# Chunk attention in a four-layer network: past-chunk sums from a table, scores in row halves, row sums from the value matmul

## The chip, the cores and the metric

One Trainium2 chip, one of its cores. The metric is device time in microseconds for one execution of the whole program (four network layers in one launch). Engines are called as in the profile: PE (TensorE matmul), PEld (its weight load), DVE (VectorE), ACT (ScalarE), POOL (GpSimd), SP (SyncE, which here issues DMAs).

## The reference

The network is: a long-convolution layer, a mixture of experts, the chunk attention, and a two-deep windowed attention with a gated feed-forward part, each with a residual and a layer norm. Only the third is changed. On 4096 tokens of width 256, with 16 heads of 16 and chunks of 64 tokens:

```python
qkv = (x @ W_qkv).reshape(B, N, 3, H, D) ...
attn = softmax(where(causal, q @ k.T * SCALE, -65000))   # inside a chunk
out_local = attn @ v
cum_k = cumsum of k.mean over chunks, shifted by one chunk   # chunks before this one
cum_v = cumsum of v.mean over chunks, shifted by one chunk
cross = sigmoid(q . cum_k * SCALE)                       # one number per token and head
out = (out_local + cross * cum_v * 0.5) @ W_out
x = layernorm(x + out)
```

## The kernel before, in words

Everything is float32. Each stage is a block in which the five engines have one instruction list each, written out by hand; the order inside an engine is the order of its list, and engines meet only at semaphores (`wait(engine, count, tile)`). Stages are separated by a barrier. `combine` (expert outputs summed, then layer norm, line 2419 on) writes the rows that `chunk_attention` (line 964 on) reads back from DRAM, and the first window stage follows.

`chunk_attention` goes through 32 tiles of 128 tokens, two chunks a tile. Each engine runs `tile(t)` once per tile, in pairs of a loop. Per tile:

- PE turns x (`turn_x`, L1324), projects q and k transposed into `ps_f` (`project`, L1332) and v into `ps_v` (`project_v`, L1340). v is computed once per chunk with the chunk's tokens standing twice among the columns of the stationary operand (`xT_twice`), so that every value row is there in both halves of the partitions.
- DVE spreads k over heads (`spread_k`, L1219): `kx` holds, for each half `n` of the width, 8 heads x 64 keys, with zeros outside the head's own 16 rows; it then sums k per chunk (L1225). POOL keeps a running k sum and running v sum from tile to tile (`running_k`, `running_v`) and masks v into pairs of heads (`v_pairs`, L1109).
- PE scores (`score`, L1369): per half and chunk one matmul of 128 rows, 64 columns of q and 512 columns of `kx`. DVE adds the mask, takes the maximum, subtracts it (L1255, L1259, L1261), ACT takes exp (L1183), DVE sums it (`sum_probs`, L1267). PE turns the probabilities (L1392), ACT copies them (L1188), PE multiplies by `v_pairs` (`values`, L1402).
- PE makes the gate arguments (`gate_args`, L1380) and the past value sums (`cumulated`, L1411 and L1412). DVE makes the gate, scales both parts and adds them (`gates`, `local_part`, `cross_part`, `both_parts`: L1274 to L1294).
- One tile later PE turns and projects the output (L1348, L1354), DVE adds the residual and takes statistics (`statistics`, L1232 to L1239), POOL raises to the power -0.5 (`row_factor`, L1126), DVE normalises (`normalise`, L1244) and SP stores.

DVE's list is `mask_and_shift(t)`, `statistics(t-1)`, `sum_probs(t)`, `normalise(t-1)`, `spread_k(t+1)`, `gates`, `local_part`, `cross_part`, `both_parts(t)`. PE's is `score(t)`, `gate_args(t)`, `turn_o(t-1)`, `turn_x(t+1)`, `project_out(t-1)`, `project(t+1)`, `project_v(t+1)`, `turn_probs(t)`, `values(t)`, `cumulated(t)`.

Of the kernel before, what the change touches and what calls it, by code (L numbers as in the profile page):

```python
# [10 lines left out]
ALU = mybir.AluOpType  # L11
ACT = mybir.ActivationFunctionType
# [948 lines left out]
C_SCALE = C_DIM ** -0.5  # L961


def chunk_attention(nc, x_in, x_out, w_qkv_dram, w_out_dram, ident_dram, causal_dram, head_mask_dram, cum_dram,
                    pair_dram, pads, prefetch=None):

    with ExitStack() as stack:
# [5 lines left out]
        head_mask = s.sbuf("head_mask", [P, 2, HH])  # L973
        cum_w = s.sbuf("cum_w", [P, 2, P])
        pair_mask = s.sbuf("pair_mask", [P, 2, C_DIM])
        zero = s.sbuf("zero", [P, KT])
# [3 lines left out]
        xT = s.sbuf("xT", [P, KT, P])  # L980
        xT_twice = s.sbuf("xT_twice", [P, KT, CH, 2, CHUNK])
        qT = s.sbuf("qT", [P, KT, P])
        kx = s.sbuf("kx", [P, KT, CH, HH, CHUNK])
        k_sum = s.sbuf("k_sum", [P, KT, CH])
        k_cum = s.sbuf("k_cum", [P, CH + 1, KT])
        k_mean = s.sbuf("k_mean", [P, KT, CH, HH])
        v = [s.sbuf(f"v{u}", [P, CH, DIM]) for u in (0, 1)]
        v_pairs = [s.sbuf(f"v_pairs{u}", [P, CH, HH, 2, C_DIM]) for u in (0, 1)]
        v_sum = [s.sbuf(f"v_sum{u}", [P, DIM]) for u in (0, 1)]
        v_add = s.sbuf("v_add", [P, DIM])  # L990
# [3 lines left out]
        total = s.sbuf("total", [P, C_HEADS])  # L994
        inv_total = s.sbuf("inv_total", [P, C_HEADS])
        cross_e = s.sbuf("cross_e", [P, C_HEADS])
# [17 lines left out]
        ps_v = s.psum("ps_v", [P, CH, DIM])  # L1014
        ps_s = s.psum("ps_s", [P, KT, HH, CHUNK])
        ps_c = s.psum("ps_c", [P, PSUM_F32])
        ps_o = s.psum("ps_o", [P, PSUM_F32])

# [4 lines left out]
        y_stored = [s.sem(f"y_stored{u}") for u in (0, 1)]  # L1023
        c = lambda name, n=1: s.count(name, n)
        xT_ps, xT_sb, qk_ps, qT_sb, v_ps, v_sb = c("xT_ps"), c("xT_sb", 2), c("qk_ps"), c("qT_sb"), c("v_ps"), c("v_sb")
        kx_done, ksum_done, kcum_done, kmean_done = c("kx_done", KT), c("ksum_done"), c("kcum_done", 3), c("kmean_done")
        pairs_done, vadd_done, vsum_done = c("pairs_done"), c("vadd_done"), c("vsum_done")
        s_ps, z_ps, added, max_done, shifted = c("s_ps"), c("z_ps"), c("added"), c("max_done"), c("shifted")
        exp_done, cross_exp, sum_done, inv_done = c("exp_done"), c("cross_exp"), c("sum_done"), c("inv_done")
        cross_plus, cross_done = c("cross_plus"), c("cross_done")  # L1030
        pT_ps, pT_sb, pv_ps, cumv_ps = c("pT_ps", 2), c("pT_sb", 2), c("pv_ps"), c("cumv_ps")
        local_done, crossed, o_done, oT_ps, oT_sb = c("local_done"), c("crossed"), c("o_done"), c("oT_ps"), c("oT_sb")
        y_ps, res_done, stats_done, mean_done = c("y_ps"), c("res_done"), c("stats_done"), c("mean_done")
        eps_done, rstd_done, y_done = c("eps_done"), c("rstd_done"), c("y_done")

        with nc.Block() as block:

            @block.sync
            def _(sp):
# [3 lines left out]
                def load_res(t, u):  # L1043
                    sp.dma_start(x_res[u][:, :], x_in[bass.ds(t * P + 1, P), :]).then_inc(res_loaded[u], DMA)

                for u in (0, 1):
                    sp.sem_inc(y_stored[u], DMA)
                    load(u, u)
                for dst, src in ((ident[:, :], ident_dram), (causal[:, :], causal_dram),
                                 (head_mask[:, :, :], head_mask_dram), (cum_w[:, :, :], cum_dram), (pair_mask[:, :, :], pair_dram),  # L1050
                                 (w_qkv[:, :, :], w_qkv_dram.rearrange("(k p) n -> p k n", p=P)),
                                 (w_out[:, :, :], w_out_dram.rearrange("(k p) n -> p k n", p=P))):
                    sp.dma_start(dst, src).then_inc(in_sem, DMA)

                for u in (0, 1):
                    load_res(u, u)
# [7 lines left out]
                with sp.Fori(0, TILES // 2 - 1) as i:  # L1064
                    for u in (0, 1):
                        wait(sp, xT_ps, i * 2 + u)
                        load(i * 2 + u + 2, u)
                        store(i * 2 + u, u)
                        load_res(i * 2 + u + 2, u)
# [6 lines left out]
            def _(pool):  # L1076
                for q in (kcum_done, kmean_done, pairs_done, vadd_done, vsum_done, rstd_done):
                    q.prime(pool)
                pool.memset(minus_half[:, :], -0.5).then_inc(consts_set, 1)
                pool.memset(k_cum[:, :, :], 0.0).then_inc(consts_set, 1)  # L1080
                pool.memset(zero[:, :], 0.0).then_inc(consts_set, 1)
                for pad in pads:
                    pool.memset(pad, 0.0).then_inc(consts_set, 1)
                for u in (0, 1):
                    pool.memset(v_sum[u][:, :], 0.0).then_inc(consts_set, 1)
                pool.wait_ge(consts_set, 7)
                pool.wait_ge(in_sem, 7 * DMA)

                def running_k(t):

                    wait(pool, kmean_done, t - 1)
                    pool.tensor_tensor(k_cum[:, 0, :], k_cum[:, CH, :], zero[:, :], ALU.add).then_inc(kcum_done.sem, 1)
                    wait(pool, ksum_done, t)
                    wait(pool, kcum_done, t, 1)
                    for n in range(CH):
                        pool.tensor_tensor(k_cum[:, n + 1, :], k_cum[:, n, :], k_sum[:, :, n], ALU.add)\
                            .then_inc(kcum_done.sem, 1)
                        wait(pool, kcum_done, t, n + 2)
                    wait(pool, z_ps, t - 1)
                    pool.tensor_tensor(k_mean[:, :, :, :],  # L1100
                                       k_cum[:, 0:CH, :].rearrange("p c k -> p k c").unsqueeze(3)
                                       .to_broadcast([P, KT, CH, HH]),
                                       head_mask[:, 1:2, :].unsqueeze(1).to_broadcast([P, KT, CH, HH]), ALU.mult)\
                        .then_inc(kmean_done.sem, 1)

                def running_v(t, u):
                    wait(pool, v_sb, t)
                    wait(pool, pv_ps, t - 2)
                    pool.tensor_tensor(v_pairs[u][:, :, :, :, :].rearrange("p c n j d -> p (c n) j d"),  # L1109
                                       v[u][:, :, :].rearrange("p c (n j d) -> p (c n) j d", j=2, d=C_DIM),  # L1110
                                       pair_mask[:, :, :].unsqueeze(1).to_broadcast([P, CH * HH, 2, C_DIM]), ALU.mult)\
                        .then_inc(pairs_done.sem, 1)
                    wait(pool, vsum_done, t - 1)
                    pool.tensor_tensor(v_add[:, :], v[u][:, 0, :], v[u][:, 1, :], ALU.add).then_inc(vadd_done.sem, 1)
                    wait(pool, vadd_done, t)
                    wait(pool, cumv_ps, t - 1)
                    pool.tensor_tensor(v_sum[1 - u][:, :], v_sum[u][:, :], v_add[:, :], ALU.add)\
                        .then_inc(vsum_done.sem, 1)

                running_k(0)  # L1120
                running_v(0, 0)

# [4 lines left out]

                def tile(t, u, i, more):
                    if not first(t):
                        row_factor(t - 1)  # L1130
                    if more:
                        running_k(t + 1)
                    if more:
                        running_v(t + 1, 1 - u)

                tile_pairs(pool, TILES // 2, tile)
                row_factor(TILES - 1)

            @block.scalar
            def _(act):  # L1140
                for q in (xT_sb, qT_sb, v_sb, exp_done, cross_exp, pT_sb, oT_sb):
                    q.prime(act)

                def turned_x(t):
                    wait(act, xT_ps, t)
                    wait(act, v_ps, t - 1)
                    act.copy(xT[:, :, :], ps_T[:, 0, 0:KT, :]).then_inc(xT_sb.sem, 1)
                    for k in range(KT):
                        last_copy = act.copy(xT_twice[:, k, :, :, :],
                                             ps_T[:, 0, k, :].rearrange("p (c t) -> p c t", c=CH).unsqueeze(2)  # L1150
                                             .to_broadcast([P, CH, 2, CHUNK]))
                    last_copy.then_inc(xT_sb.sem, 1)
# [6 lines left out]
                def keep_v(t, u):  # L1159
                    wait(act, v_ps, t)  # L1160
                    wait(act, cumv_ps, t - 2)
                    wait(act, vadd_done, t - 2)
                    act.copy(v[u][:, :, :], ps_v[:, :, :]).then_inc(v_sb.sem, 1)
# [6 lines left out]
                turned_x(0)  # L1170
                keep_q(0)
                keep_v(0, 0)

                def gate_exp(t):
# [15 lines left out]
                def tile(t, u, i, more):  # L1190
                    gate_exp(t)
                    if not first(t):
                        turned_o(t - 1)
# [1478 lines left out]
```

## Time and profile before

| | us |
|---|---|
| median of 3 runs (3181.62 to 3185.7) | 3183.85 |
| profiled execution: its own time | 3180.22 |
| profiled execution: span on the core | 3178.4 |

A profile is one execution. Its span runs from the first to the last instruction, and its own time is 1.8 us longer. A timeline line gives the start, the length, the engine, the source line and the operation with its operands; several like ones in a row are merged, with their count. "PEclk" is the granted clock of TensorE, 1.00 being the higher of its two levels (2.4 GHz; the lower is 1.2 GHz).

### The profile page before, as it was taken

What the parts mean: (1) busy time and instruction counts of PE and PEld (TensorE: products, weight loads), DVE (VectorE), ACT (ScalarE), POOL (GpSimd) and SP (SyncE); (2) the same over time, 40 slices, a digit from 0 to 9 for tenths busy, and PEclk for the clock granted to TensorE, in tenths of its full rate; (3) what the DMA queues carried; (4) which work ended last, traced back from release to release, by engine and by line L of the source; (5) the groups of instructions that cost most, each with busy time, mean ns of one, the idle gap of its engine ahead of it and who ended that gap; (6) DMA issues with size and microseconds to landing.
All of it is one profiled execution on the core that took longest, in us unless ns stands there. A gap on an engine that the chain in (4) does not pass through costs nothing. (4 is left out here: it accounts for less than half of the span.)

```text
span 3178.4 us, 60888 instructions
## 1 busy us (share of the span) xinstructions
PE 2724.4 (86%) x20008; PEld 1964.7 (62%) x20009; DVE 1694.6 (53%) x4449; ACT 1127.2 (35%) x2610; POOL 670.1 (21%) x682
## 2 busy tenths in 40 slices
PE   4877776899999829999799999969989999996998
PEld 1446666899999716666455555545645555553655
DVE  4765455111111169999677777733327777773343
ACT  1650031222222233333265555521116555552111
POOL 0000030222222103333222222210112222221211
PEclk9989985899999969999799999989999999998999
DMA  2117633455555451111211111111121111111121
GB/s 57 33 53 231 205 107 116 163 181 181 181 181 181 149 180 36 32 33 35 66 51 54 54 54 54 50 63 50 42 71 44 54 54 53 53 53 56 49 68 37
DMA packets 232306, 275.37 MB, mean 87 GB/s; under 512 B 20842, under 2 KB 206467, under 8 KB 232070
## 3 DMA queue, kind: packets, MB, share of 16 engines
q1 hardware_dynamic: 208380, 236.13, 23.5%
q10 hardware_dynamic: 16906, 18.88, 2.0%
q0 software_dynamic: 6912, 18.88, 1.9%
q8 instruction: 72, 1.18, 0.1%
q14 instruction: 36, 0.29, 0.0%
HBM read 233.29 MB, written 40.54 MB: 86 GB/s over the span
## 5 line engine op out<-in xcount | busy, mean ns | idle before, releaser
L272 POOL TENSOR_TENSOR win_inv_norm<-win_norm,win_minus_half 128x8 f32<-128x8 f32 x128 | 236.0, 1862 | 727.7 <-DVE win_norm L395 727.7
L310 ACT ACTIVATE win_probs<-win_masked,win_bias,win_inv_norm 128x256 f32<-128x256 f32 x512 | 303.0, 595 | 90.7 <-DVE win_bias L424 90.7
L2384 PEld LDWEIGHTS expert_ps_h<-expert_xT,first_high 128*128 128x128 f32 x2304 | 270.4, 193 | 5.5 <-issue 1.9
L2384 PE MATMUL expert_ps_h<-expert_xT,first_high 128*128 128x128 f32 x2304 | 271.0, 276 | 1.3 <-DVE expert_xT L2348 0.7
L2403 PE MATMUL expert_ps_y<-first_low,expert_hT 128*128 x1152 | 260.4, 379 | 0.0
L418 DVE CUSTOM_DVE_ANT_0 win_masked<-win_ps_s,win_mask 128x256 f32<-128x256 f32 x512 | 196.4, 421 | 119.8 <-issue 96.9
L495 PE MATMUL win_ps_qk<-last_w_qkv,win_hT 128*128 128x512 f32 x512 | 253.9, 620 | 1.4 <-issue 1.4
L2403 PEld LDWEIGHTS expert_ps_y<-first_low,expert_hT 128*128 128x128 f32 x1152 | 213.3, 190 | 26.1
L2336 ACT ACTIVATE expert_hT<-expert_ps_h 128x512 f32<-128x512 f32 x144 | 86.1, 598 | 282.9 <-PE expert_ps_h L2384 282.9
L950 PE MATMUL ffn_ps_y<-last_w_down,ffn_hidden 128*128 128x256 f32 x768 | 174.4, 381 | 5.5 <-DVE ffn_hidden L885 5.5
L940 PE MATMUL ffn_ps_a<-ffn_hT,last_w_up 128*128 128x512 f32 (+1 forms) x384 | 177.8, 592 | 0.0
L885 DVE SCALAR_TENSOR_TENSOR ffn_hidden<-ffn_ps_a,ffn_bias_up,ffn_act_g 128x512 f32<-128x512 f32 x96 | 71.8, 748 | 181.1 <-ACT ffn_act_g L820 181.1
L2348 DVE COPY expert_xT<-expert_ps_x 128x256 f32<-128x256 f32 x72 | 30.6, 425 | 254.8 <-PE expert_ps_x L2373 254.8
L950 PEld LDWEIGHTS ffn_ps_y<-last_w_down,ffn_hidden 128*128 128x128 f32 x768 | 143.7, 190 | 36.6 <-DVE ffn_hidden L885 11.1
L550 PE MATMUL win_ps_T<-win_ident,win_probs 128*128 128x128 f32 x1024 | 159.7, 279 | 0.0
L535 PE MATMUL win_ps_s<-win_kT,win_qT 64*128 64x256 f32 x1024 | 147.9, 408 | 11.5 <-DVE win_top L418 10.7
L940 PE MATMUL ffn_ps_g<-ffn_hT,last_w_up 128*128 128x512 f32 x320 | 153.4, 602 | 3.6 <-ACT ffn_hT L805 3.6
L317 ACT COPY win_pT<-win_ps_T 128x512 f32<-128x512 f32 x256 | 148.2, 579 | 21.7 <-PE win_ps_T L550 21.6
L820 ACT ACTIVATE ffn_act_g<-ffn_ps_g,ffn_bias_up 128x512 f32<-128x512 f32 x80 | 55.0, 687 | 284.3 <-PE ffn_ps_a L940 284.3
L550 PEld LDWEIGHTS win_ps_T<-win_ident,win_probs 128*128 128x128 f32 x1024 | 116.2, 141 | 59.5 <-issue 46.6
L2313 POOL DMA_INDIRECT out_rows<-expert_y,first_choice_of x72 | 71.1, 988 | 360.8 <-DVE expert_y L2359 360.8
L2359 DVE COPY expert_y<-expert_ps_y 128x256 f32<-128x256 f32 x72 | 30.6, 425 | 217.8 <-PE expert_ps_y L2403 217.8
(266 smaller groups left out, 5182.5 us busy)
## 6 DMA issues: line engine op xcount, KB each, us to landing
first_high<-expert_up SPq DMA_DIRECT2D x72, 1024.0 KB, 5.0
first_low<-taps_by_start SPq DMA_DIRECT2D x32, 576.0 KB, 5.0
first_low<-taps_by_start ACTq DMA_DIRECT2D x32, 576.0 KB, 4.8
win_inv_wide<-inv_rows SPq DMA_DIRECT2D x128, 128.0 KB, 3.0
first_low<-expert_down SPq DMA_DIRECT2D x8, 1024.0 KB
first_low<-out_rows SPq DMA_DIRECT2D x16, 512.0 KB, 8.7
win_rot<-rotary SPq DMA_DIRECT2D x64, 128.0 KB, 2.2
inner<-win_y SPq DMA_DIRECT2D x64, 128.0 KB, 1.7
```

Source lines behind the costliest of these rows:

```text
L272: pool.tensor_tensor(inv_norm[u][:, a, :], norm2[:, a, :], minus_half[:, :], ALU.pow)\
L310: act.activation(probs[:, p % 2, j, :], masked[:, p % 2, j, :], ACT.Exp, bias=bias[:, p, j:j + 1], scale=inv_norm[u][:, 0, h:h + 1], accum ...
L317: act.copy(pT[:, p, :, :], ps_T[:, p % 2, :, :]).then_inc(pT_sb.sem, 1)
L418: dve.tensor_tensor_reduce(out=masked[:, p % 2, j, :], in0=ps_s[:, j, p % 2, :], in1=mask[:, which, :, :].rearrange("p a k -> p (a k)"), s ...
L495: mm = pe.matmul(ps_qk[:, a, :], hT[u][:, k, :], w_qkv[:, k, a * INNER:(a + 1) * INNER], start=(k == 0), stop=(k == KT - 1))
L535: mm = pe.matmul(ps_s[:, j, p % 2, :], qT[half, p, :], kT[half, p, :, :].rearrange("d a k -> d (a k)"), start=True, stop=True)
L550: mm = pe.transpose(ps_T[:, p % 2, n, :], probs[:, p % 2, n // 2, (n % 2) * P:(n % 2 + 1) * P], ident[:, :])
L940: mm = pe.matmul(bank[0:m, f % 2, :], w_up[:, k, cols:cols + m], hT[:, k, :], start=(k == 0), stop=(k == KT - 1))
L950: mm = pe.matmul(ps_y[:, b, (n % 2) * DIM:(n % 2 + 1) * DIM], hidden[:, f, n * P:(n + 1) * P], w_down[:, f, :], start=(f == 0), stop=(f == ...
L2336: act.activation(hT[u][:, 4 * n:4 * n + 4, :], ps_h[:, u, n, :].rearrange("p (f t) -> p f t", f=4), ACT.Gelu)\
L2384: mm = pe.matmul(ps_h[:, u, n, f * P:(f + 1) * P], w_up[u][:, k, cols], xT[u][:, k, :], start=(k == 0), stop=(k == KT - 1))
L2403: mm = pe.matmul(ps_y[:, u, 0:DIM], hT[u][:, f, :], w_down[:, bass.ds((expert * FT + f) * DIM, DIM)], start=(f == 0), stop=(f == FT - 1))
```

## The change

- `combine` gets a PE part: 32 matmuls that sum x over all chunks before each chunk, into a table `prefix` of 64 rows, stored to DRAM. At the start `chunk_attention` loads it, turns it and multiplies by the k and v columns of `W_qkv`: `cum_k` stays on the chip, `cum_v` goes to DRAM. The running sums of POOL, DVE's k sum and PE's `cumulated` go. SP loads for each tile its two rows of `cum_v`, each spread over 64 partitions (`before_v`).
- `score` uses half the rows at a time: `kx` is 4 heads wide instead of 8, and each matmul has 64 rows, 64 columns of q, 256 columns of `kx`.
- `v_pairs` gets two extra columns of ones per pair of heads, so that `values` gives the probability sums too; `sum_probs` goes.
- v is projected once (`xT_twice` goes) and ACT copies it into `v_pairs` with four copies of 64 partitions x 128 (`keep_v`); POOL's masking goes.
- The order: PE projects and scores tile t+1 inside tile t, DVE finishes the outputs of t-1 and normalises t-2.

```diff
@@ sp
+                def load_before(t, u):
+                    wait(sp, crossed, t - 2)
+                    for ch in range(CH):
+                        sp.dma_start(before_v[u][ch * CHUNK:(ch + 1) * CHUNK, :],
+                                     cum_v_dram[bass.ds(t * CH + ch, 1), :].to_broadcast([CHUNK, DIM]))
...
+                    load(t + 2, u)
+                    load_before(t, u)
+                    load_res(t, u)
+                        store(t - 2, u)
@@ pool
+                        before_k(t + 1, 1 - u)
+                        row_factor(t - 2)
@@ act
+                    for ch in range(CH):
+                        for j in (0, 1):
+                            rows = slice(j * CHUNK, (j + 1) * CHUNK)
+                            mm = act.copy(v_pairs[u][rows, ch, :, j * C_DIM:(j + 1) * C_DIM],
...
+                        turned_o(t - 2)
+                    keep_v(t, u)
+                        keep_q(t + 1)
+                    score_exp(t)
+                        turned_x(t + 2, u)
+                    turned_probs(t, 0)
+                    turned_probs(t, 1)
+                        gate_exp(t + 1, 1 - u)
@@ dve
-                    dve.reduce_sum(k_sum[:, :, :].rearrange("p k c -> p (k c)"),
-                    dve.reduce_sum(total[:, :], probs[:, :, :], axis=AX_X).then_inc(sum_done.sem, 1)
+                    dve.reciprocal(inv_total[:, :].rearrange("p (n j) -> p n j", j=2), by_pair[:, :, 2 * C_DIM:PAIR])\
...
                     mask_and_shift(t)
+                        spread_k(t + 1)
+                        factors(t - 1, 1 - u)
+                        outputs(t - 1, 1 - u, i + u - 1)
+                        statistics(t - 2, u, i - 1)
+                        both_parts(t - 1)
+                        normalise(t - 2, u, i - 1)
@@ pe
+                def score(t):
+                    for n, j in ((0, 0), (0, 1), (1, 0), (1, 1)):
+                        rows = slice(j * CHUNK, (j + 1) * CHUNK)
+                        for ch in range(CH):
+                            q = slice(ch * CHUNK, (ch + 1) * CHUNK)
+                            mm = pe.matmul(ps_s[q, j, n * HALF:(n + 1) * HALF, :].rearrange("p h k -> p (h k)"), qT[rows, n, q],
+                                           kx[rows, n, ch, :, :].rearrange("p h k -> p (h k)"), start=True, stop=True)
...
+                        turn_o(t - 2)
+                        project(t + 1, 1 - u)
+                        project_out(t - 2)
+                        turn_x(t + 2, u, i + 1)
+                        project_v(t + 1, 1 - u)
                     turn_probs(t, 0, more)
                     turn_probs(t, 1, more)
+                        score(t + 1)
+                    values(t, u)
+                        gate_args(t + 1, 1 - u)
@@ combine, pe
+                for t in range(TILES):
+                    pe.wait_ge(y_done, t + 1)
+                    start = CHUNKS - 2 - CH * t
+                    mm = pe.matmul(ps_prefix[:, 0:DIM], after[:, start:start + CHUNKS], x_all[:, t, :],
```

## Rows read from the trace of the kernel before

**Rows 1.** Busy time by stretch: core, stretch, length, engines, granted clock, DMA.

```profile
1160.00:1180.00 20.00, 8.31 (x44) 6.04 (x44) 3.11 (x4) 3.35 (x7) 3.24 (x13) 0.64 0.60 203
...
1179.58:1539.93 360.35, 325.05 (x2852) 246.37 (x2848) 347.98 (x583) 132.15 (x310) 129.21 (x249) 1.00 0.11 33
```

**Rows 2.** Instructions of one tile: min/median/max ns, first and last start.

```profile
L1255 DVE TENSOR_TENSOR chunk_scores<-chunk_ps_s,chunk_causal x32: 1208/1210/1225, 1179.6 to 1539.9; 128x1024 f32<-128x1024 f32 x32
```

**Rows 3.** Timeline of one tile, DVE and one POOL instruction.

```profile
1300.51 1.22 DVE L1267 TENSOR_REDUCE chunk_total<-chunk_probs 128x16 f32<-128x1024 f32 x1
1301.77 0.25 DVE L1269 RECIPROCAL chunk_inv_total<-chunk_total 128x16 f32<-128x16 f32 x1
...
1302.18 2.35 DVE L1219 TENSOR_TENSOR chunk_kx<-chunk_ps_f,chunk_head_mask 128x1024 f32<-128x1024 f32 x2
...
1304.45 0.41 DVE L1225 TENSOR_REDUCE chunk_k_sum<-chunk_ps_f 128x4 f32<-128x256 f32 x1
1304.78 0.16 DVE L1274 TENSOR_SCALAR chunk_cross_d<-chunk_cross_e 128x16 f32<-128x16 f32 x1
...
1305.77 1.27 POOL L1109 TENSOR_TENSOR chunk_v_pairs<-chunk_v,chunk_pair_mask 128x512 f32<-128x512 f32 x1
1305.92 1.40 DVE L1294 TENSOR_TENSOR chunk_o<-chunk_o_local,chunk_o_cross 128x256 f32<-128x256 f32 x1
1307.24 1.21 DVE L1255 TENSOR_TENSOR chunk_scores<-chunk_ps_s,chunk_causal 128x1024 f32<-128x1024 f32 x1
```

**Rows 4.** Same view, end of the stage, DVE and POOL.

```profile
1551.25 0.42 DVE L1294 TENSOR_TENSOR chunk_o<-chunk_o_local,chunk_o_cross 128x256 f32<-128x256 f32 x1
...
1556.13 0.15 DVE L1239 TENSOR_SCALAR chunk_var_eps<-chunk_mean_var 128x1 f32<-128x1 f32 x1
1556.36 0.55 POOL L1126 TENSOR_TENSOR chunk_rstd<-chunk_var_eps,chunk_minus_half 128x1 f32<-128x1 f32 x1 [10.88 <-DVE chunk_var_eps L1239]
1556.94 0.41 DVE L1244 TENSOR_SCALAR chunk_y<-chunk_res,chunk_mean_var,chunk_rstd 128x256 f32<-128x256 f32 x1 [0.66 <-POOL chunk_rstd L1126]
```

**Rows 5.** Instructions of one line in the window stage, as Rows 2.

```profile
L371 DVE TENSOR_TENSOR win_by_cos<-win_ps_qk,win_rot_s x128: 636/690/693, 1571.0 to 2875.1; 128x512 f32<-128x512 f32 x128
```

**Rows 6.** Timeline, PE, parts of one tile of the chunk stage.

```profile
1304.67 1.94 PE L1369 MATMUL chunk_ps_s<-chunk_kx,chunk_qT 128*64 128x512 f32 x8
1306.44 0.35 PE L1380 MATMUL chunk_ps_c<-chunk_k_mean,chunk_qT 128*64 128x8 f32 x8
...
1311.03 1.89 PE L1340 MATMUL chunk_ps_v<-chunk_w_qkv,chunk_xT_twice 128*128 128x256 f32 x8
...
1315.25 0.70 PE L1411 MATMUL chunk_ps_c<-chunk_v_sum,chunk_cum_w 128*128 128x256 f32 x2
...
1316.31 1.08 PE L1369 MATMUL chunk_ps_s<-chunk_kx,chunk_qT 128*64 128x512 f32 x4
```

**Rows 7.** Timeline, PE, scores of the window stage.

```profile
1584.39 1.13 PE L535 MATMUL win_ps_s<-win_kT,win_qT 64*128 64x256 f32 x8
```

**Rows 8.** Timeline of the window stage, POOL and DVE, and one line's instructions.

```profile
1718.38 3.72 POOL L272 TENSOR_TENSOR win_inv_norm<-win_norm,win_minus_half 128x8 f32<-128x8 f32 x2 [11.76 <-DVE win_norm L395]
1719.91 0.69 DVE L384 TENSOR_TENSOR win_turned<-win_by_cos,win_by_sin 128x512 f32<-128x512 f32 x1
...
L384 DVE TENSOR_TENSOR win_turned<-win_by_cos,win_by_sin x128: 691/693/693, 1572.3 to 2876.5; 128x512 f32<-128x512 f32 x128
```

**Rows 9.** Instructions of one ACT copy from PSUM, as Rows 2.

```profile
L1163 ACT COPY chunk_v<-chunk_ps_v x32: 586/586/587, 1176.4 to 1534.2; 128x512 f32<-128x512 f32 x32
```

**Rows 10.** Landing of the x load (L1041), and a DMA issue group of the page.

```profile
DMA to landing us min/median/max: 1.9/2.1/5.4
...
win_inv_wide<-inv_rows SPq DMA_DIRECT2D x128, 128.0 KB, 3.0
```

**Rows 11.** Timeline, PE, start of the chunk stage.

```profile
1169.49 0.69 PE L1324 MATMUL chunk_ps_T<-chunk_ident,chunk_x 128*128 128x128 f32 x2 [72.29 <-DMA chunk_w_out<-W_out]
1171.19 3.49 PE L1332 MATMUL chunk_ps_f<-chunk_xT,chunk_w_qkv 128*128 128x128 f32 x16 [1.01 <-ACT chunk_xT_twice L1149]
```

More of the change, by code:

```diff
@@ L972, in chunk_attention @@
         causal = s.sbuf("causal", [P, CHUNK])
[L973 to L976, printed above, removed]
+        head_mask = s.sbuf("head_mask", [P, HALF + HH])
+        prefix = s.sbuf("prefix", [CHUNKS, DIM])
+        prefix_T = s.sbuf("prefix_T", [P, KT, CHUNKS])
+        cum_k = s.sbuf("cum_k", [P, KT, CHUNKS])
+        cum_v = s.sbuf("cum_v", [CHUNKS, DIM])
+        before_v = [s.sbuf(f"before_v{u}", [P, DIM]) for u in (0, 1)]
         minus_half = s.sbuf("minus_half", [P, 1])
@@ L1062, in store, with tile @@
                     sp.dma_start(x_out[bass.ds(t * P + 1, P), :], y[u][:, :]).then_inc(y_stored[u], DMA)
[L1064 to L1069, printed above, removed]
+                def load_before(t, u):
+                    wait(sp, crossed, t - 2)
+                    for ch in range(CH):
+                        sp.dma_start(before_v[u][ch * CHUNK:(ch + 1) * CHUNK, :],
+                                     cum_v_dram[bass.ds(t * CH + ch, 1), :].to_broadcast([CHUNK, DIM]))\
+                            .then_inc(before_loaded[u], DMA)
+                sp.wait_ge(cum_v_sb, 1)
+                sp.dma_start(cum_v_dram, cum_v[:, :]).then_inc(cum_v_stored, DMA)
+                sp.wait_ge(cum_v_stored, DMA)
+                def tile(t, u, i, more):
+                    if not beyond(t + 2):
+                        wait(sp, xT_ps, t)
+                        load(t + 2, u)
+                    load_before(t, u)
+                    load_res(t, u)
+                    if not before(t, 2):
+                        store(t - 2, u)
+                tile_pairs(sp, TILES // 2, tile)
                 for u in (0, 1):
@@ L1086, in _ @@
-                pool.wait_ge(consts_set, 7)
+                pool.wait_ge(consts_set, 3)
                 pool.wait_ge(in_sem, 7 * DMA)
[L1089 to L1118, printed above, removed]
@@ L1142, in _, with turned_x @@
                     q.prime(act)
-                def turned_x(t):
+                act.wait_ge(in_sem, 7 * DMA)
+                def turned_x(t, u):
                     wait(act, xT_ps, t)
[L1146 to L1152, printed above, removed]
+                    wait(act, v_ps, t - 2)
+                    act.copy(xT[u][:, :, :], ps_T[:, 1, KT:2 * KT, :]).then_inc(xT_sb.sem, 1)
                 def keep_q(t):
@@ L1168, in turned_o, with gate_exp @@
                     act.copy(oT[:, :, :], ps_T[:, 1, 0:KT, :]).then_inc(oT_sb.sem, 1)
[L1170 to L1174, printed above, removed]
+                def gate_exp(t, u):
                     wait(act, z_ps, t)
-                    wait(act, cross_plus, t - 1)
-                    act.activation(cross_e[:, :], ps_c[:, 0:C_HEADS], ACT.Exp, scale=-C_SCALE).then_inc(cross_exp.sem, 1)
+                    wait(act, cross_plus, t - 2)
+                    act.activation(cross_e[u][:, :], ps_z, ACT.Exp, scale=-C_SCALE).then_inc(cross_exp.sem, 1)
                 def score_exp(t):
@@ L1346, in turn_o @@
                     wait(pe, o_done, t)
+                    wait(pe, pT_sb, t + 1 if not beyond(t + 1) else t)
+                    wait(pe, xT_sb, t + 3 if not beyond(t + 3) else TILES - 1)
                     for k in range(KT):
@@ L1385, in turn_probs @@
                     wait(pe, exp_done, t)
+                    wait(pe, pT_sb, t - 1, b + 1)
                     if b == 1:
-                        wait(pe, oT_sb, t - 1)
-                    elif more:
-                        wait(pe, xT_sb, t + 1)
+                        if not before(t, 2):
+                            wait(pe, oT_sb, t - 2)
+                        wait(pe, xT_sb, t + 2 if not beyond(t + 2) else TILES - 1)
                     flat = probs[:, :, :].rearrange("p (n j) k -> p n (j k)", j=2)
@@ L1391, in turn_probs, with values @@
                     for n in range(4):
+                        if b == 1 and n == 3 and more:
+                            score_ready(t + 1)
                         mm = pe.transpose(ps_T[:, b, n, :], flat[:, 4 * b + n, :], ident[:, :])
                     mm.then_inc(pT_ps.sem, 1)
-                def values(t, u, b):
-                    wait(pe, pairs_done, t)
-                    wait(pe, res_done, t - 1)
-                    wait(pe, pT_sb, t, b + 1)
-                    for n in range(4 * b, 4 * b + 4):
+                def values(t, u):
+                    wait(pe, v_sb, t)
+                    wait(pe, local_done, t - 1)
+                    wait(pe, cross_exp, t)
+                    for m in range(HH):
+                        wait(pe, pT_sb, t, m // 4 + 1)
+                        n = m // 2 % 2 * 4 + m // 4 * 2 + m % 2
@@ L1415, in tile @@
+                pe.wait_ge(consts_set, 3)
+                all_before()
+                project(0, 0)
+                turn_x(1, 1, 0)
+                pe.wait_ge(cum_v_sb, 1)
+                project_v(0, 0)
+                pe.wait_ge(cum_k_sb, 1)
+                score_ready(0)
+                score(0)
+                gate_args(0, 0)
                 def tile(t, u, i, more):
-                    score(t)
-                    gate_args(t)
-                    if not first(t):
-                        turn_o(t - 1)
+                    if not before(t, 2):
+                        turn_o(t - 2)
@@ L1420, in tile @@
                     if more:
[L1421 to L1423 removed]
+                        project(t + 1, 1 - u)
+                    if not before(t, 2):
+                        project_out(t - 2)
+                    if not beyond(t + 2):
+                        turn_x(t + 2, u, i + 1)
                     if more:
[L1425 to L1427 removed]
+                        project_v(t + 1, 1 - u)
@@ L2549, in chunk_constants @@
     own = (np.arange(P)[:, None] // C_DIM == np.arange(HH)[None, :]).astype(np.float32)
-    every = np.full((P, P), 1.0 / (4 * CHUNK), np.float32)
-    second = every * (np.arange(P)[None, :] >= CHUNK)
-    pair = np.arange(P)[:, None, None] // CHUNK == np.arange(2)[None, :, None]
-    pair = (pair * np.ones((1, 1, C_DIM))).astype(np.float32)
-    return causal, np.stack([own, own / CHUNK], 1).astype(np.float32), np.stack([every, second], 1).astype(np.float32), pair
+    half = own[:, :HALF] + own[:, HALF:]
+    after = (np.arange(2 * CHUNKS - 2)[None, :] >= CHUNKS - 1 + np.arange(P)[:, None] // CHUNK).astype(np.float32)
+    ones = np.zeros((P, CH, HH, PAIR), np.float32)
+    for j in range(2):
+        ones[j * CHUNK:(j + 1) * CHUNK, :, :, 2 * C_DIM + j] = 1.0
+    head_mask = np.concatenate([half, own / CHUNK], 1).astype(np.float32)
+    return causal, head_mask, after, ones
 def filter_constants():
@@ L2578, in network @@
     taps_by_start = dram("taps_by_start", DIM, STARTS * SPANS)
+    prefix, cum_v = [dram(n, CHUNKS, DIM) for n in ("prefix", "cum_v")]
     x_rows, out_rows = dram("x_rows", TOKENS, DIM), dram("out_rows", TOP_K * TOKENS + ROWS, DIM)
```

303 lines of the change are left out of this document (165 added, 138 removed).

## The prediction

> **What bounds the kernel now.** I read the page's table of engines and its 40 slices first: PE is busy for most of the span, but no one engine bounds all of it, so the stage has to be cut out. The table by stretch does that. Between the first and the last mask of the chunk stage DVE is busy for 347.98 of 360.35 us, PE for 325.05, ACT for 132.15, POOL for 129.21, and the granted clock is 1.00, the 2.4 GHz level [rows 1]. The 32 masks start from 1179.6 to 1539.9 us, so a tile takes 360.3 / 31 = 11.62 us [rows 2]. The waits of the stage then show DVE waiting for nobody worth naming, while PE, ACT and POOL all wait for DVE. The timeline of a tile shows DVE's instructions back to back, and in it one odd length: the addition of the two parts takes 1.40 us beside POOL's masking of the values [rows 3], and 0.42 us at the end of the stage, where POOL does nothing [rows 4]. So DVE's list is the time of a tile now, and PE, with 325.05 / 31 = 10.49 us, is close behind.
>
> **DVE, part by part.** I take pieces from start to start, so that they add up to the 11.62.
>
> - The sum of the probabilities goes: 1300.51 to 1301.77, 1.26 us [rows 3]. The ones in the value matmul replace it; the reciprocal stays.
> - The k sum goes: 1304.45 to 1304.78, 0.33 us [rows 3].
> - The k spread halves: two of 128x1024 take 2.27 us [rows 3]. Two of 128x512 lie between half of that, 1.14, and twice 0.69 = 1.38, a multiplication of that shape from PSUM [rows 5]. I take 1.25, a saving of 1.02.
> - The addition of the two parts: 1.32 us start to start [rows 3] becomes 0.42 [rows 4], as POOL's three large operations are gone. Saving 0.90; nothing, if POOL was not the cause.
> - A new wait. Normalise needs POOL's power of the variance. At the end of the stage, with nothing between, DVE ends the variance at 1556.28 and starts normalise at 1556.94, 0.66 us later [rows 4]. Before, the sum of the probabilities stood there and covered it. Now only the addition does, 0.42 us: 0.24 us are left open. Behind that wait stands the next mask, and with it the next exp. Bounds: 0 (as before) and 0.66.
> - The gate's cross part now reads `before_v` instead of PSUM, the output part and the reciprocal read PSUM with a stride: same element counts, counted at nothing, within 0.1 either way.
>
> 11.62 - 1.26 - 0.33 - 1.02 - 0.90 + 0.24 = 8.35 us a tile, between 8.0 and 8.9.
>
> **PE.** `cumulated` goes, 1315.25 to 1316.31, 1.06 us; `project_v` halves, 1.89 to about 0.95; the scores take 1304.67 to 1306.44, 1.77 us, now [rows 6]. Their column count stays (16 instructions of 256 instead of 8 of 512), so the gain depends on how many run at a time. With the full array eight instructions of 256 columns take 1.89 us, 0.24 each [rows 6]. With half the columns of the array 512 take the same, 1.94 / 8, so two run side by side [rows 6]; with half the rows 256 take 1.13 / 8 = 0.14, also two side by side [rows 7]. Rows and columns halved together stand in no row: between two at a time (1.77 us, nothing gained) and four (0.89). I take four, since both kinds of halving pair up here. The page "TensorEngine Tiling (Array Packing)" of the Trainium skill, section Tiling Modes, lists 64x64 as four independent tiles; by that the score would be 0.89 us, by pairs alone 1.77. PE's sum is 10.49 - 1.06 - 0.94 - 0.88 = 7.6 us, under DVE's 8.35, or 8.5, over it.
>
> PE's order matters as much. After exp(t) come the turned probabilities, score(t+1), the values and the gate arguments, then the old outputs and the next projections until exp(t+1). The ACT copies of the turned probabilities, for which PE waited before, now lie behind score(t+1). The one wait I see is that for exp, some 0.7 us a tile.
>
> **ACT.** The copies of x twice and of v go, four of 64x128 come; one of 128x512 takes 0.586 us [rows 9], so four take less than 2.34. ACT's 132.15 / 31 = 4.26 us cannot reach 8. But exp stands behind keep_v and keep_q in ACT's list, and keep_q waits for the projection, so this order has its own rival below. POOL keeps a mask and a power; nothing slow is ahead of the power in its list any more.
>
> **SP.** Five DMAs a tile instead of three, in one list. load_res waits for the residual addition of t-2, the store for normalise(t-2), and the next load of x queues behind that store. x lands 1.9 to 2.1 us after issue [rows 10]; the turn that needs it comes about 3 us into PE's tile, and x(t+2) is asked for about 1 us into it. A miss of some tenths goes into the 0.7 us that PE waits for exp anyway. The spread rows of `cum_v` land like the window stage's spread, 3.0 us [rows 10], a tile before they are used.
>
> **Both ends.** The stage loads 557 KB of tables with ones and a prefix of 64 KB instead of 144 KB: 0.48 MB at 203 GB/s [rows 1] is 2.3 us, plus one DMA issue; I take 2.5, between 1 and 3. PE starts when the constants have landed [rows 11]. Its prologue gains the turning of the prefix and its copy, 1 us, and 12 matmul instructions: at the clock of that stretch 16 of 128 columns take 3.49 us, 0.22 each [rows 11], so 8 of 64 columns at most 1.75 and 4 of 256 columns, at twice that, 1.75. Against that half a k spread (1.0), half a score (0.9) and one pair of copies (0.65) go: +2, between 0 and 4. At the end of `combine` the prefix needs a matmul, a copy and a DMA after the last row, beside the last store: +0.5, between 0 and 2. After the last mask the past value sums no longer stand on the path, but the normalisation has one more tile to go: -1, between -3 and +2. Together +4.
>
> **The sum.** 31 x (11.62 - 8.35) = 101.4 us less, 4 more at the ends: 97.4 less. The profiled execution took 3180.2 us, 1.8 over its span, so 3082.8; the median of the runs lies 3.6 above that execution, so **3086 us**. 0.2% is 6.4 us, about what a measurement of this kernel can tell from no change.
>
> **Rivals.**
>
> - *Scores only in pairs.* PE needs 8.5 us and about 0.25 us of hand-overs, PE becomes the bound at 8.75: 31 x 0.40 = 12 more, 3098. For it: no row shows four. Against: two kinds of pairs do. 0.13.
> - *POOL still in DVE's way.* The power now runs exactly beside the addition, whose inputs both lie in SBUF. If one waits for the other, normalise starts 0.42 + 0.55 us after the variance instead of 0.66 [rows 4], 0.31 more, with hand-over 0.35: 3097. Against it: in the window stage an addition of two SBUF operands inside a power of POOL takes 0.69 us, and all 128 take 691 to 693 ns [rows 8]. The page "GPSIMD Engine Reference" of the Trainium skill, section Specifications, says that POOL shares its SBUF interfaces with VectorE and contends with VectorE instructions that have two SBUF inputs; the masking beside the addition [rows 3] agrees, the power [rows 8] does not. 0.09.
> - *Exp comes late.* turned_o, four copies and keep_q stand ahead of exp. If each copy costs the full 0.586 [rows 9], exp slips behind the mask by about half a microsecond, PE's loop by as much, and the tile is near 9.0: 20 more, 3106. 0.10.
> - *The other side: PE's clock.* If the sparser array work and the wait for exp let the granted clock fall to the lower level, PE's 7.6 us become 15.2, and the stage runs at that: 31 x 6.85 = 212 more, 3298, slower than before. It decides from a mean clock of 7.6 / 11.5 = 0.66 down. Against it: 1.00 through the whole stage now; the 0.64 of the entry [rows 1] stands where PE had waited 72.29 us [rows 11]. 0.03.
> - *Better than forecast*: DVE at 8.0 with the wait covered, 3075. 0.06.
>
> **Chances.** The forecast, 0.59, has a range of its own of 3077 to 3096 (8.1 to 8.5 us a tile and the ends). With the cases at 3097 and 3098, and part of that at 3106, the range is 3070 to 3106. Faster by over 0.2%: 0.96; within: 0.01; slower: 0.03, the clock.
>
> **What would show it.** In the changed kernel's profile: masks 8.35 us apart; no sum of probabilities; the addition of the parts at 0.42 us; an idle time of 0.2 to 0.3 us ahead of normalise, put down to POOL; the 16 score instructions within 0.9 us; PE waiting for exp, and DVE for nothing else. If DVE waits for scores, or for the values, PE or ACT has become the bound and the prediction is wrong by that wait, 31 times.

## The result and the profile after

The changed kernel took 3087.22 us (median of 4 runs, 3083.66 to 3097.3), the kernel before 3184.77 us (3181.62 to 3189.83): a ratio of 0.9697, interval 0.9671 to 0.9723. The profiled execution took 3086.58 us, with a span of 3084.7.

The table by stretch, from the first mask to the last (core, stretch, length, PE, PEld, DVE, ACT, POOL, granted clock, DMA share, GB/s), and the masks' own row:

```profile
1183.48:1442.13 258.65, 235.45 (x2847) 188.00 (x2848) 236.08 (x509) 131.34 (x339) 26.75 (x59) 1.00 0.19 60
```

```profile
L1258 DVE TENSOR_TENSOR chunk_scores<-chunk_ps_s,chunk_causal x32: 1214/1222/1226, 1183.5 to 1442.1; 128x1024 f32<-128x1024 f32 x32
```

258.65 / 31 = 8.34 us a tile, where [rows 2] gave 11.62. PE's busy time fell from 325.05 us [rows 1] to 235.45, which is 7.60 a tile; the clock stayed at 1.00. One tile in the timeline, with the addition of the tile ahead of it, DVE and POOL (start, length, instruction, idle time ahead and its releaser):

```profile
1323.05 0.43 DVE L1293 TENSOR_TENSOR chunk_o<-chunk_o_local,chunk_o_cross 128x256 f32<-128x256 f32 x1
...
1324.24 1.22 DVE L1258 TENSOR_TENSOR chunk_scores<-chunk_ps_s,chunk_causal 128x1024 f32<-128x1024 f32 x1
...
1327.89 1.28 DVE L1224 TENSOR_TENSOR chunk_kx<-chunk_ps_f,chunk_head_mask 128x512 f32<-128x512 f32 x2
...
1329.09 0.24 DVE L1272 RECIPROCAL chunk_inv_total<-chunk_ps_o 128x16 f32<-128x16 f32 x1
...
1329.84 0.41 DVE L1286 TENSOR_TENSOR chunk_o_cross<-chunk_before_v,chunk_cross 128x256 f32<-128x256 f32 x1
1330.17 0.42 DVE L1237 TENSOR_TENSOR chunk_res<-chunk_ps_vy,chunk_x_res 128x256 f32<-128x256 f32 x1
...
1331.30 0.15 DVE L1244 TENSOR_SCALAR chunk_var_eps<-chunk_mean_var 128x1 f32<-128x1 f32 x1
1331.41 0.42 DVE L1293 TENSOR_TENSOR chunk_o<-chunk_o_local,chunk_o_cross 128x256 f32<-128x256 f32 x1
1331.54 0.70 POOL L1121 TENSOR_TENSOR chunk_rstd<-chunk_var_eps,chunk_minus_half 128x1 f32<-128x1 f32 x1 [7.45 <-DVE chunk_var_eps L1244]
...
1332.27 0.41 DVE L1249 TENSOR_SCALAR chunk_y<-chunk_res,chunk_mean_var,chunk_rstd 128x256 f32<-128x256 f32 x1 [0.44 <-POOL chunk_rstd L1121]
1332.73 1.23 DVE L1258 TENSOR_TENSOR chunk_scores<-chunk_ps_s,chunk_causal 128x1024 f32<-128x1024 f32 x1
```

The addition (L1293) is back at 0.42 us from the 1.40 of [rows 3]. The idle time ahead of normalise (L1249) is there, but it is 0.44 us, and POOL's power lasts 0.70 us where [rows 4] has 0.55. The waits of the same stretch (engine, tile, line waited for: us in total, times, longest):

```profile
ACT chunk_probs L1178 <- DVE chunk_scores L1264: 38.4, 31, 1.5
...
PE chunk_ps_T L1409 <- ACT chunk_probs L1178: 17.4, 30, 1.5
...
DVE chunk_y L1249 <- POOL chunk_rstd L1121: 12.7, 29, 0.5
...
PE chunk_ps_T L1335 <- DMA chunk_x<-stage: 5.7, 13, 0.6
...
DVE chunk_scores L1258 <- PE chunk_ps_s L1383: 4.0, 3, 2.1
```

DVE waits for POOL's power, and three times, at the start, for scores. PE waits 17.4 / 31 = 0.6 us a tile for exp and a little for x. The start shows in the timeline, masks alone:

```profile
1183.49 1.23 DVE L1258 TENSOR_TENSOR chunk_scores<-chunk_ps_s,chunk_causal 128x1024 f32<-128x1024 f32 x1 [1.25 <-PE chunk_ps_s L1383]
...
1190.56 1.23 DVE L1258 TENSOR_TENSOR chunk_scores<-chunk_ps_s,chunk_causal 128x1024 f32<-128x1024 f32 x1 [2.13 <-PE chunk_ps_s L1383]
...
1197.72 1.22 DVE L1258 TENSOR_TENSOR chunk_scores<-chunk_ps_s,chunk_causal 128x1024 f32<-128x1024 f32 x1 [0.62 <-PE chunk_ps_s L1383]
```

The first two tiles take 7.07 and 7.16 us: DVE has no old outputs or statistics in them yet and waits for the scores. The other 29 take (1442.1 - 1197.72) / 29 = 8.43. Before, the first two took 11.21 and 11.49 (masks at 1179.58, 1190.79 and 1202.28) and the other 29 (1539.9 - 1202.28) / 29 = 11.64. So the settled tile gained 3.21 us, and each of the first two 4.2. Below, "settled" means from the third mask on.

### The profile page after: what moved, and what is told of

It is laid out like the page before. It is cut to its first block and busy times, and to the rows that moved or that the text cites. A ratio compares the mean times of both kernels' runs of the same rounds, so it can differ in the third digit from the quotient of the medians.

```text
span 3084.7 us, 60969 instructions
## 1 busy us (share of the span) xinstructions
PE 2660.4 (86%) x20086; PEld 1919.5 (62%) x20087; DVE 1584.0 (51%) x4387; ACT 1127.9 (37%) x2644; POOL 565.3 (18%) x486
## 5 line engine op out<-in xcount | busy, mean ns | idle before, releaser
L495 PEld LDWEIGHTS win_ps_qk<-last_w_qkv,win_hT 128*128 128x128 f32 x512 | 89.4, 194 | 88.3 <-issue 88.3
```

What stands on the lines that cost most here:

```text
L495: mm = pe.matmul(ps_qk[:, a, :], hT[u][:, k, :], w_qkv[:, k, a * INNER:(a + 1) * INNER], start=(k == 0), stop=(k == KT - 1))
```

## The experiments

The theory: DVE's list is the tile's time, before and after; the addition was long because of POOL's masking beside it; PE, ACT and the load of x have room. The rivals: PE's scores or the late exp set the tile; the addition was long for a reason of its own.

**POOL's masking moved off the addition, in the kernel before.**

```diff
@@ pool, running_v, ahead of the masking
                     wait(pool, pv_ps, t - 2)
+                    wait(pool, o_done, t - 1)
```

> The kernel before with one wait more: POOL's masking of the values waits for the addition of the two parts. Theory (POOL's two-input operation holds the addition of two SBUF operands): the addition falls from 1.40 to 0.42 us, the tile from 11.62 to between 10.7 and 11.1 us (POOL's three operations may now meet the subtraction of the maximum instead), 16 to 28 us off the whole: 3156 to 3168. Rival (the addition is slow for a reason of its own): 1.40 us, 11.6 us a tile, no change.

3164.34 us against 3185.82, ratio 0.9938 (0.9922 to 0.9954). The masks' row, the addition's row of the groups by line (busy us, mean ns, idle), and the timeline around the next mask:

```profile
L1256 DVE TENSOR_TENSOR chunk_scores<-chunk_ps_s,chunk_causal x32: 1223/1225/1226, 1182.4 to 1524.9; 128x1024 f32<-128x1024 f32 x32
```

```profile
L1295 DVE TENSOR_TENSOR chunk_o<-chunk_o_local,chunk_o_cross 128x256 f32<-128x256 f32 x31 | 13.2, 425 | 2.8
```

```profile
1347.93 1.28 POOL L1110 TENSOR_TENSOR chunk_v_pairs<-chunk_v,chunk_pair_mask 128x512 f32<-128x512 f32 x1 [0.71 <-DVE chunk_o L1295]
1347.98 1.23 DVE L1256 TENSOR_TENSOR chunk_scores<-chunk_ps_s,chunk_causal 128x1024 f32<-128x1024 f32 x1 [0.22 <-PE chunk_ps_s L1370]
1349.16 0.73 POOL L1115 TENSOR_TENSOR chunk_v_add<-chunk_v 128x256 f32<-128x256 f32 x1
1349.23 1.22 DVE L1260 TENSOR_REDUCE chunk_top<-chunk_scores 128x16 f32<-128x1024 f32 x1
1349.97 0.73 POOL L1118 TENSOR_TENSOR chunk_v_sum<-chunk_v_sum,chunk_v_add 128x256 f32<-128x256 f32 x1
1350.49 1.29 DVE L1262 TENSOR_TENSOR chunk_scores<-chunk_scores,chunk_top 128x1024 f32<-128x1024 f32 x1
```

The addition takes 425 ns, with the same operands and the same list; the tile is (1524.9 - 1182.4) / 31 = 11.05 us. So the 0.90 us were POOL's doing. 0.57 us of it is gained; DVE now waits 9.9 us over the 32 masks for the scores, 0.31 each, since PE was close behind, as [rows 1] had it. POOL's masking now stands beside the mask, which has one operand in SBUF, and neither is longer for it (1.23 and 1.28). Of the 97.6 us that the whole change gains, this one line gives 21.

**Statistics ahead of the division**, in the changed kernel, so that the division and the products lie between the variance and normalise.

```diff
@@ dve, tile
+                    if not before(t, 2):
+                        statistics(t - 2, u, i - 1)
                     if not before(t, 1):
                         factors(t - 1, 1 - u)
                         outputs(t - 1, 1 - u, i + u - 1)
-                    if not before(t, 2):
-                        statistics(t - 2, u, i - 1)
```

> The changed kernel with DVE's statistics(t-2) ahead of factors and outputs(t-1), so that these cover POOL's power. Theory (DVE's list is the tile): the 0.44 us of idle time ahead of normalise goes, the power takes 0.55 instead of 0.70 us, the tile falls from 8.34 to 7.9 us, 14 us off: 3073. Rival (PE is as near to the bound): DVE waits for scores instead, 8.1 to 8.3 us a tile, 3080 to 3087.

3079.89 us, ratio 0.9679 (0.9663 to 0.9694). Masks' row, and from the timeline the power and the end of a tile:

```profile
L1258 DVE TENSOR_TENSOR chunk_scores<-chunk_ps_s,chunk_causal x32: 1215/1219/1226, 1189.9 to 1438.5; 128x1024 f32<-128x1024 f32 x32
```

```profile
1331.80 0.54 POOL L1121 TENSOR_TENSOR chunk_rstd<-chunk_var_eps,chunk_minus_half 128x1 f32<-128x1 f32 x1 [7.25 <-DVE chunk_var_eps L1244]
...
1332.41 0.42 DVE L1286 TENSOR_TENSOR chunk_o_cross<-chunk_before_v,chunk_cross 128x256 f32<-128x256 f32 x1
1332.92 0.43 DVE L1293 TENSOR_TENSOR chunk_o<-chunk_o_local,chunk_o_cross 128x256 f32<-128x256 f32 x1
1333.27 0.41 DVE L1249 TENSOR_SCALAR chunk_y<-chunk_res,chunk_mean_var,chunk_rstd 128x256 f32<-128x256 f32 x1
```

The wait is gone, and the power takes 0.54 us again. 8.02 us a tile, 0.12 over the expectation: the wait stood on the path, but not all of its 0.44 us comes back. The addition now follows its own operand directly, 0.51 us after `chunk_o_cross` starts instead of the 0.33 that the next instruction took above. And the residual addition, which now stands directly behind the k spread, starts 1.27 us after it on average where the reciprocal started 1.20 after it. The rival, DVE waiting for the scores, does not show behind the first tiles: from 1205 us on there is one such wait, of 0.6 us.

**The scores in another order**, alternating two of the four quarters of the array in turn.

```diff
-                    for n, j in ((0, 0), (0, 1), (1, 0), (1, 1)):
+                    for n, j in ((0, 0), (1, 0), (0, 1), (1, 1)):
```

> The changed kernel with the order of the eight score matmuls changed so that neighbours share their rows: two can run side by side instead of four. Theory: the 16 instructions take 1.7 to 1.8 us instead of 0.9; PE's wait for exp, 0.63 us a tile, takes most of it, the tile becomes 8.6 to 8.75 us with DVE waiting for PE, 3095 to 3099. Rival (four never ran at a time, or the wait covers all): 8.34 us, 3087.

3089.61 us, ratio 0.9704 (0.9687 to 0.9721), 8.35 us a tile; the 16 instructions took 1.11 us, not 1.7. The expectation missed: the sixteen take as long in this order. How many run side by side in either order no row shows directly. So this says nothing of PE's room; the doubled scores below do.

**ACT's copies twice**: four more copies of 64x128 a tile, into a tile that nobody reads.

```diff
@@ act, keep_v
                             rows = slice(j * CHUNK, (j + 1) * CHUNK)
+                            act.copy(extra[u][rows, ch, :, j * C_DIM:(j + 1) * C_DIM],
+                                     ps_v[ch * CHUNK:(ch + 1) * CHUNK, :]
+                                     .rearrange("p (n j d) -> p n j d", j=2, d=C_DIM)[:, :, j, :])
```

> The changed kernel with four more ACT copies of 64x128 per tile, into tiles that nothing reads, about 1.0 us ahead of exp in ACT's list. Theory (DVE's list is the tile, ACT waits 1.2 us for the subtraction ahead of exp): 8.3 to 8.5 us a tile, 3087 to 3092, some of it because the output projection waits for these copies. Rival (exp already comes late, ACT and PE make the tile): 1.0 us more a tile, 9.3 us, 3118.

3095.3 us, ratio 0.9724 (0.9708 to 0.974), and the masks 8.35 us apart in a span of 3088.4: between the masks the stage is no longer. The expectation had 3087 to 3092, and why the median lies 8 us higher stays open. The profiled execution is the fastest of the four, at 3090.23 us; it starts its first mask 4.2 us later than the changed kernel's profile, and the slower three have no profile. ACT waits 31.1 us for the subtraction instead of 38.4. The four copies take 1.08 us together, so even twice of them don't make exp late.

**The sum of the probabilities put back**, as a load on DVE between the statistics and the addition.

```diff
@@ dve, tile, ahead of both_parts
+                    wait(dve, exp_done, t)
+                    dve.reduce_sum(total[:, :], probs[:, :, :], axis=AX_X)
```

> The changed kernel with one thing put back: VectorE sums the 128x1024 probabilities into a vector of its own, between the statistics and the addition of the two parts (the division still takes its sums from the columns of the values, so the sum is only a load on VectorE). Theory: VectorE is the bound at 8.34 us a tile, so the sum's price of the kernel before (1.26 us) is paid, but the sum lies between the variance and the normalise and covers GpSimd's power, whose wait of 0.44 us a tile goes: 8.34 + 1.26 - 0.44 = 9.16 us a tile, and 31 x 0.82 = 25 us more, about 3112 us. Rival, the wait is not covered or the sum pays in full: 9.60 us a tile, 3126 us. Rival, TensorE is the bound as much as VectorE and the sum fits into slack: 8.4 to 8.7 us, under 3100 us.

3104.09 us, ratio 0.9755 (0.974 to 0.977). Timeline of one tile, then POOL's part of it:

```profile
1334.14 0.15 DVE L1245 TENSOR_SCALAR chunk_var_eps<-chunk_mean_var 128x1 f32<-128x1 f32 x1
1334.21 1.21 DVE L1311 TENSOR_REDUCE chunk_total<-chunk_probs 128x16 f32<-128x1024 f32 x1
1335.34 0.42 DVE L1294 TENSOR_TENSOR chunk_o<-chunk_o_local,chunk_o_cross 128x256 f32<-128x256 f32 x1
1335.67 0.41 DVE L1250 TENSOR_SCALAR chunk_y<-chunk_res,chunk_mean_var,chunk_rstd 128x256 f32<-128x256 f32 x1
1335.99 1.22 DVE L1259 TENSOR_TENSOR chunk_scores<-chunk_ps_s,chunk_causal 128x1024 f32<-128x1024 f32 x1
```

```profile
1334.37 0.54 POOL L1122 TENSOR_TENSOR chunk_rstd<-chunk_var_eps,chunk_minus_half 128x1 f32<-128x1 f32 x1 [8.17 <-DVE chunk_var_eps L1245]
```

The masks run from 1187.7 to 1460.9: 8.81 us, 0.47 more, where 0.82 was expected. The sum covers the power, and the wait is gone, as expected. But two prices were off: the sum costs 1.13 us start to start here, not 1.26, and from the addition's start to the next mask it is 0.65 us, where the changed kernel has 1.19 and 1.32 in turn (1323.05 to 1324.24 and 1331.41 to 1332.73 above). So the wait of 0.44 us had cost more than its idle time, 0.54 to 0.67 us. 0.09 of that is overlap lost ahead of the wait: here normalise starts 0.33 us after the start of an addition that lasts 0.42. The rest lies between normalise and the mask, 0.32 us here and 0.33 and 0.46 in turn there; what makes every second one longer no run shows.

**x a tile earlier**: the load of x of tile t+3 in tile t, ahead of the store that it had queued behind; x of tile 2 is loaded ahead of the loop.

```diff
@@ sp, tile
-                    if not beyond(t + 2):
-                        wait(sp, xT_ps, t)
-                        load(t + 2, u)
                     load_before(t, u)
                     load_res(t, u)
+                    if not beyond(t + 3):
+                        wait(sp, xT_ps, t + 1)
+                        load(t + 3, 1 - u)
```

> The changed kernel with the load of x issued a whole tile earlier: in tile t, after the loads of the value prefix and the residual and ahead of the store, x of tile t+3. Theory: VectorE sets the tile, and TensorE's waits for x (5.7 us over 13 tiles) lie in slack: they go, TensorE's wait for the exponential grows from 0.6 us a tile by what they were, and the tile stays at 8.34 us: within 3 us of 3087. Rival, TensorE's work from x on is late for VectorE's key spreading or masking: 0.1 to 0.2 us a tile less, 3 to 6 us.

3087.0 us, ratio 0.97 (0.9685 to 0.9715), 8.35 us a tile. From its waits:

```profile
PE chunk_ps_T L1417 <- ACT chunk_probs L1186: 28.4, 30, 1.5
```

PE's waits for x are gone, and its wait for exp has grown from 17.4 to 28.4 us, by more than the 5.7 us that PE had waited for x. It waited for x in time that it had.

**Both, statistics first and x earlier.** The edits are the two shown.

> The changed kernel with the statistics ahead of the division and products (as in the run before, 8.02 us a tile) and the load of x a tile earlier. With VectorE's wait for the power gone, TensorE's slack is only about 0.4 us a tile, so a late x could now reach VectorE. Theory: VectorE is still the bound, the tile stays at 8.0 us, 3078 to 3081 us. Rival, TensorE's waits for x did set some of the tiles: 7.8 to 7.9 us a tile, 3073 to 3076 us.

3079.22 us (3073.51 to 3083.17), ratio 0.9676 (0.9662 to 0.969); 7.97 us a tile against 8.02. This is the fastest of the versions, level with statistics first alone: some 8 us under the changed kernel, nearly all from the order on DVE. The 0.05 us a tile over statistics first is the residual addition, which starts 1.22 us after the k spread on average instead of 1.27: with the wait for the power gone, a late x did reach DVE, as the rival had it, but by far less than its 0.1 to 0.2.

**The scores twice**, the second pass writing the same values again.

```diff
-                    for n, j in ((0, 0), (0, 1), (1, 0), (1, 1)):
+                    for n, j in ((0, 0), (0, 1), (1, 0), (1, 1), (0, 0), (0, 1), (1, 0), (1, 1)):
```

> The changed kernel with TensorE doing the sixteen score instructions of a tile twice over (the second pass writes the same values again). It adds about 0.85 us of TensorE's time a tile, by the rate of the first pass, to 7.6 us. Theory: TensorE's idle time (0.75 us a tile, mostly its wait for the exponential) takes most of it, and the rest makes TensorE the bound: 8.4 to 8.7 us a tile, 3089 to 3099 us, with its wait for the exponential near zero and a new wait of VectorE for the scores. This is also the rival of the prediction in which the scores run in pairs, 8.75 us a tile. Rival, TensorE's chain from the exponential on is already what VectorE's loop hangs on: the whole 0.85 us is paid, 9.2 us a tile, 3113 us. Rival, TensorE is far from the bound: 8.34 us.

3090.41 us, ratio 0.9718 (0.9703 to 0.9733). PE's part of a tile in the timeline, and the masks' row:

```profile
1342.37 1.09 PE L1409 MATMUL chunk_ps_T<-chunk_ident,chunk_probs 128*128 128x128 f32 x8 [0.29 <-ACT chunk_probs L1178]
1343.38 1.96 PE L1383 MATMUL chunk_ps_s<-chunk_kx,chunk_qT 64*64 64x256 f32 x32
```

```profile
L1258 DVE TENSOR_TENSOR chunk_scores<-chunk_ps_s,chunk_causal x32: 1214/1222/1226, 1186.3 to 1446.8; 128x1024 f32<-128x1024 f32 x32
```

The second pass costs PE 1.96 - 1.09 = 0.87 us. The first two tiles, in which PE is the bound, are longer by just that: masks at 1186.29, 1194.22 and 1202.24, so 7.93 and 8.02 us for 7.07 and 7.16. The settled tile is (1446.8 - 1202.24) / 29 = 8.43, as without it. PE had 0.87 us to spare. PE's wait for exp fell from 17.4 to 6.1 us, but it did not become the bound of the settled tile, as the expectation had it: DVE waits for scores three times, 6.6 us in all, ahead of the first three masks.

## Why the prediction came out as it did

**The tile.** 8.35 was forecast and 8.34 is the mean, but the step "a new wait" was mis-sized, and other errors hid it. Of the settled tile, forecast against measured, start to start:

- *The sum and the k sum*: both gone, 1.26 and 0.33, as said.
- *The k spread*: 1.20 us left (1327.89 to 1329.09) for 1.25.
- *The addition*: 0.42, as said, and POOL was the cause; the first experiment shows it in the kernel before.
- *The new wait*: forecast 0.24, measured 0.44. From the addition's start to normalise's it is 0.86 us for 0.66. The forecast took the power at 0.55 us, a length read where DVE stood idle [rows 4]. Beside the addition it takes 0.70; beside the reciprocals and products (statistics first) and beside the sum (sum put back), 0.54. So the row had been read in the wrong company. The page "GPSIMD Engine Reference" of the Trainium skill, section Specifications, has POOL contend with VectorE instructions with two SBUF inputs; the trace agrees for the power beside the addition, and in the prediction's rival it was POOL's side, not DVE's, that paid: 0.15 us in length and 0.20 in the wait, where the rival had 0.35.
- *The pieces counted at nothing*: between the cross product and what follows 0.33 us, where the addition behind it had taken 0.50 (1364.08 after 1363.58 in a tile before); normalise 0.33 to 0.46 where it had taken 0.24 (1360.10 to 1360.34). The first is shorter, the second longer; with the spread and smaller ones they take 0.14 us off again, net.

The row that the prediction set against its rival [rows 8] shows POOL's side too. One power of that stage in the timeline, and all of them:

```profile
1718.38 1.64 POOL L272 TENSOR_TENSOR win_inv_norm<-win_norm,win_minus_half 128x8 f32<-128x8 f32 x1 [11.76 <-DVE win_norm L395]
```

```profile
L272 POOL TENSOR_TENSOR win_inv_norm<-win_norm,win_minus_half x128: 1635/1646/2124, 1574.6 to 2876.6; 128x8 f32<-128x8 f32 x128
```

The two powers of [rows 8] take 3.72 us together and the first of them 1.64, so the second, beside DVE's instructions with two SBUF operands, takes 2.08. The prediction read there that DVE's addition is not longer, and put the power's own lengthening at nothing. (That the second power is longer only for its company is not tested; in the chunk stage the two runs that move the power show it.)

So the settled tile gained 3.21 us where 3.27 was forecast, and the first two tiles, of which the prediction did not speak, gained 4.2 each. 29 x 3.21 + 8.5 = 101.6, beside 101.4.

**PE.** The sum of 7.6 us was met in the mean (7.60). The scores, forecast at the price of four at a time:

```profile
1330.14 1.09 PE L1383 MATMUL chunk_ps_s<-chunk_kx,chunk_qT 64*64 64x256 f32 x16
1331.16 1.13 PE L1421 MATMUL chunk_ps_o<-chunk_v_pairs,chunk_pT 128*64 128x34 f32 x32
```

From start to start, as the 1.77 us of before were read, they take 1.02 us where 0.89 was forecast, and 0.87 as a second pass. The page "TensorEngine Tiling (Array Packing)" of the Trainium skill, section Tiling Modes, lists 64x64 as four independent tiles; the trace agrees in time, 0.054 us an instruction in the second pass against 0.24 with the full array [rows 6]. But the rival "scores only in pairs" was priced wrongly, as far as the doubled scores stand for it: PE with 0.87 us more did not make a tile of 8.75. It left the settled tile at 8.43 and lengthened the stage by 260.5 - 258.65 = 1.9 us, so that rival would have come in near the forecast (3090.41 with the doubled scores), not at 3098. Both parts of its price were too large: PE with the doubled scores is busy 236.26 of 240.00 us between 1200 and 1440, which is 8.30 us of a tile of 8.43 where the rival had 8.5, and leaves 0.13 for hand-overs where it had 0.25.

**ACT and SP.** Exp was not late: the four copies take 1.08 us, where the bound was 2.34, and doubled they left the tile at 8.35. The miss of x fell into PE's wait, as said; the run with x earlier shows it.

**The clock** stayed at 1.00 through the stage; the rival of a slower kernel did not come up.

**The ends.** From the profiles: the stage starts 1.1 us later than before, PE 2.2 later after that, the first mask 0.6 later after PE's start, and the next stage begins 19.76 us after the last mask instead of 20.37. Together +3.3, forecast +4. Not much can be made of the parts: with statistics first and with the sum put back, whose edits act only after the first mask, that mask starts at 1189.9 and 1187.7 us, where the changed kernel's profile has 1183.5; in the profiles of all seven of its variants it starts between 1186.3 and 1190.1. The stages behind, which the change does not touch, took 4.7 us longer, and 1.6 to 4.5 longer in those seven; why stays open. That makes the account: 3178.4 - 101.7 + 3.3 + 4.7 = 3084.7, the span. The prediction had nothing for that 4.7, and added 3.6 for the median over the profiled run; the one stood in for the other by chance. The tile's mean is owed to the mechanism and to errors that cancel, and that the time came out within 1.2 us is luck on top.

## What to carry to other kernels

A duration belongs to its company: before a sum rests on a row, look at what the neighbour engine does during it, there and in the new place. When a list on one engine is the bound, add it up start to start, and expect a wait to cost more than its idle time where the instructions around it would overlap (0.54 to 0.67 us for 0.44 here). An engine close to the bound can be asked for its room directly, by giving it a known load twice.

## What the runs showed of the hardware

- POOL and DVE lengthened each other's instructions both ways. Beside a 128x512 multiplication on POOL, a 128x256 addition of two SBUF operands on DVE took 1.40 us instead of 0.42; beside that addition, a power of 128x1 on POOL took 0.70 us instead of 0.54. Masks and sums with one SBUF operand on DVE neither lost nor cost time (1.23 and 1.28 us side by side, 1.21 and 0.54). The page "SBUF — State Buffer" of the Trainium skill, section Who interferes with whom, draws the line at the same place, two SBUF inputs against at most one; these rows agree. Which of the two pays was not the same each time: against the multiplication it was DVE, against the power POOL, and in the window stage DVE's instructions of two SBUF operands kept 0.69 us beside a power [rows 8].
- Sixteen score instructions of 64 rows, 64 columns and 256 moving columns took 1.09 us with the last one's length, 0.87 as a second pass right behind a first (0.054 each), and 1.11 when the quarters were issued in another order.
